# Fills behind the preparation's loads, four half steps gathered early, three row buffers and eight on-chip half steps in the last layer of a graph network

### Which function is being tuned?

```python
dst = minimum((100000 * uniform(50000) ** 2).astype(int32), 99999)   # then sorted, src with it

# first layer: relational, 16 edge types made of 8 basis matrices
h = maximum(layernorm(x), 0)
W = einsum('rb,bio->rio', w_comp, weight)
msg = einsum('ni,rio->rno', h, W)[etypes, src]
x = x + segment_sum(msg, dst, 100000) + h_bias

# second part: encoder and two layers of means over neighbours
h = maximum(layernorm(x), 0)
g = leaky(h @ enc_w + enc_b)                       # leaky(v) = v if v >= 0 else 0.1 v
for l in range(2):
    agg = segment_sum(g[src], dst, 100000) * inv_deg
    g = leaky(agg @ lin_l_w[l] + lin_l_b[l] + g @ lin_r_w[l])
return x + g
```

### Which lines change?

- Preparation. The sorted destinations and the two columns of row ends are loaded ahead of the edge types, which wait for the destinations; the row ends are now issued by ACT. Two fills rather than four are issued before these loads, after the vector engine's set-up. Eleven rather than fourteen fills lie in the preparation, and those that SP issues wait for the edge types. Four half steps rather than three are gathered. The one-hot matrix of the edge types is made earlier in the vector chain, and the coefficient matmuls start before the turned columns.
- Relational pass. The counting of fills stands behind the first half step's statistics on the vector engine (the functions between are only moved). `RING` is renamed `X_RING` there, its value stays 6.
- Layer 1. Three gather buffers rather than two; the carry of a tile runs one tile later, and so does what follows it; the last eight half steps' means stay in SBUF, mostly in tensors that are no longer used, so they are neither spilled nor read back, and their scatters wait only for the rows.

```diff
-    FILLS_EARLY = 4
-    FILLS_MIDDLE = 14
-    AHEAD = 3
-    RING = 6
+    FILLS_EARLY = 2
+    FILLS_MIDDLE = 11
+    AHEAD = 4
+    X_RING = 6
...
-                    dve.wait_ge(s_bias_row, DMA)
-                    nc.vector.tensor_copy(fill_rows[:].rearrange("p (j f) -> p j f", f=P),
-                                          bias_row[:].unsqueeze(1).to_broadcast([P, FILL // P, P])).then_inc(s_filler, 1)
-
-                    dve.wait_ge(s_dst, 3 * DMA)
-                    link(nc.vector.tensor_tensor(down[:], nxt[:], cur[:], ALU.is_lt))
-                    nc.vector.reduce_sum(downs[0:100, :], down[:], AX.X).then_inc(s_downs, 1)
...
+                    dve.wait_ge(s_dst, 3 * DMA)
+                    link(nc.vector.tensor_tensor(down[:], nxt[:], cur[:], ALU.is_lt))
+                    nc.vector.reduce_sum(downs[0:100, :], down[:], AX.X).then_inc(s_downs, 1)
                     dve.wait_ge(s_total, 1)
                     link(nc.vector.tensor_copy(unsorted[:], total[:]))
+                    dve.wait_ge(s_bias_row, DMA)
+                    nc.vector.tensor_copy(fill_rows[:].rearrange("p (j f) -> p j f", f=P),
+                                          bias_row[:].unsqueeze(1).to_broadcast([P, FILL // P, P])).then_inc(s_filler, 1)
...
                 @block.scalar
                 def _(act):
+                    by_row = dst_s.rearrange("(r k) -> r k", k=ROW)
+                    with nc.allow_non_contiguous_dma(reason="one destination of each row"):
+                        act.dma_start(prev_col[1:ROWS, :], by_row[0:ROWS - 1, ROW - 1:ROW]).then_inc(s_edge, DMA)
+                        act.dma_start(succ_col[0:ROWS - 1, :], by_row[1:ROWS, 0:1]).then_inc(s_edge, DMA)
+                    act.wait_ge(s_dst_rows, DMA)
                     for g in range(GROUPS):
...
                 @block.sync
                 def _(sp):
                     sp.dma_start(src_i[0:ROWS, :], src_s.rearrange("(r k) -> r k", k=ROW)).then_inc(s_src, DMA)
-                    by_row = dst_s.rearrange("(r k) -> r k", k=ROW)
-                    sp.dma_start(dst_i[0:ROWS, :], by_row).then_inc(s_dst_rows, DMA)
-                    with nc.allow_non_contiguous_dma(reason="one destination of each row"):
-                        sp.dma_start(prev_col[1:ROWS, :], by_row[0:ROWS - 1, ROW - 1:ROW]).then_inc(s_edge, DMA)
-                        sp.dma_start(succ_col[0:ROWS - 1, :], by_row[1:ROWS, 0:1]).then_inc(s_edge, DMA)
+                    sp.dma_start(dst_i[0:ROWS, :], dst_s.rearrange("(r k) -> r k", k=ROW)).then_inc(s_dst_rows, DMA)
+                    sp.wait_ge(s_typ, GROUPS * DMA)
                     for m in range(FILLS_EARLY, FILLS_MIDDLE):
                         wait_filled(sp, m - 2)
                         if m == FILLS_MIDDLE - 4:
@@ -512,6 +513,11 @@
                     link(nc.vector.tensor_scalar(is_node[:], here[:], float(N), None, ALU.is_lt))
...
+                    link(nc.vector.tensor_copy(own[:, 0, :], own_i[:]))
+                    link(nc.vector.tensor_tensor(own[:, 1, :], own[:, 0, :], ident[:], ALU.mult))
+                    link(nc.vector.reduce_sum(own_type[:], own[:, 1, :], AX.X))
+                    dve.wait_ge(s_typ, GROUPS * DMA)
+                    nc.vector.tensor_scalar(onehot[:], typ_b[:], own_type[:], None, ALU.is_equal).then_inc(s_one, 1)
                     dve.wait_ge(s_back, 1)
                     link(nc.vector.tensor_copy(carry_col[:], carry_back[:]))
                     link(nc.vector.tensor_scalar(firsts[:], first[:], carry_col[:], None, ALU.max))
...
-                    link(nc.vector.tensor_copy(own[:, 0, :], own_i[:]))
-                    link(nc.vector.tensor_tensor(own[:, 1, :], own[:, 0, :], ident[:], ALU.mult))
-                    link(nc.vector.reduce_sum(own_type[:], own[:, 1, :], AX.X))
-                    dve.wait_ge(s_typ, GROUPS * DMA)
-                    nc.vector.tensor_scalar(onehot[:], typ_b[:], own_type[:], None, ALU.is_equal).then_inc(s_one, 1)
                     for k, col in enumerate((dst_c, kept_c, inv_c, run_c)):
                         keep_column(k + 1, col)
...
-                    pe.wait_ge(s_ready, 1)
-                    for k in range(1, 4):
-                        turn(k)
-                    pe.wait_ge(s_run, 1)
-                    pe.wait_ge(s_col, 1)
-                    turn(4)
-
                     pe.wait_ge(s_comp, GROUPS * DMA)
                     pe.wait_ge(s_one, 1)
                     for t in range(GT):
+                        if t == 3 * TILES_IN_BANK:
+                            pe.wait_ge(s_ready, 1)
+                            for k in range(1, 4):
+                                turn(k)
+                            pe.wait_ge(s_run, 1)
+                            pe.wait_ge(s_col, 1)
+                            turn(4)
                         n, at = t // TILES_IN_BANK, t % TILES_IN_BANK * (GROUPS * B)
...
-                gat = buf("gat", [P, 2, HALF, WIDE])
+                RING = 3
+                gat = buf("gat", [P, RING, HALF, WIDE])
                 act_gat = buf("act_gat", [P, 2, HALF, P]) if l else gat
                 rows = buf("rows", [P, 2, HALF, P])
                 run_b = buf("run_b", [P, 2, HALF * P], U8)
@@ -1488,18 +1489,25 @@
                 sums = buf("sums", [P, HALF, P])
                 sum_ps = [bank(f"sum_ps{i}") for i in range(2)]
                 row_ps = [bank(f"row_ps{i}") for i in range(2)]
-                s_gathered = [[psem(f"gathered{q}{j}") for j in range(HALF)] for q in range(2)]
+                s_gathered = [psem(f"gathered{g}") for g in range(RING)]
                 s_added = [[psem(f"added{q}{j}") for j in range(HALF)] for q in range(2)]
                 s_runb = [psem(f"run_b{q}") for q in range(2)]
                 s_same, s_open, s_leaked = psem("same_made"), psem("open_made"), psem("leaked")
                 s_summed, s_carried, s_rowed = psem("summed"), psem("carried"), psem("rowed")
                 s_rows, s_start = psem("rows_ready"), psem("carry_zeroed")
+                assert HALVES % 2 == 0
                 s_mixed, s_node_mixed = psem("gathered_pairs_added"), psem("node_pairs_added")
                 if l:
                     s_spilled = [psem(f"spilled{q}") for q in range(2)]
                     s_back = [psem(f"back{q}") for q in range(2)]
                     pairs = buf("pairs", [P, WALK, NB, 2 * P])
+                    KEPT = 8
                     late = buf("late", [P, 2, HALF, P])
+                    kept_more = buf("kept_rows", [P, 2, HALF, P])
+                    idle = [coef[:].rearrange("p t b -> p (t b)")[:, k * HALF * P:(k + 1) * HALF * P] for k in range(3)]
+                    idle += [fill_rows[:, k * HALF * P:(k + 1) * HALF * P] for k in range(2)]
+                    idle += [w_basis[:].rearrange("p b o -> p (b o)")[:, 0:HALF * P]]
+                    kept_rows = [a.rearrange("p (j f) -> p j f", f=P) for a in idle] + [kept_more[:, k, :, :] for k in range(2)]
                     s_late = [[psem(f"late{q}{j}") for j in range(HALF)] for q in range(2)]
 
                 node_done = buf("node_done", [P, 2, WALK, BLOCK])
@@ -1708,15 +1716,12 @@
                                            channel_multiplier=0).then_inc(s_limits, 1)
 
                         def gather(m, j):
-                            q, t = m % 2, m * HALF + j
-                            if m >= 2:
-                                if not l:
-                                    pool.wait_ge(s_summed, tile(m - 2, j))
-                                elif j == 0:
-                                    pool.wait_ge(s_mixed, m - 1)
+                            g, t = m % RING, m * HALF + j
+                            if m >= RING and j == 0:
+                                pool.wait_ge(s_mixed, m - RING + 1)
                             nc.gpsimd.indirect_dma_start(
-                                gat[:, q, j, :], None, source,
-                                bass.IndirectOffsetOnAxis(ap=src_c[:, t:t + 1], axis=0)).then_inc(s_gathered[q][j], DMA)
+                                gat[:, g, j, :], None, source,
+                                bass.IndirectOffsetOnAxis(ap=src_c[:, t:t + 1], axis=0)).then_inc(s_gathered[g], DMA)
 
                         def put(rows_, t, done_):
                             nc.gpsimd.indirect_dma_start(
@@ -1729,9 +1734,13 @@
                                 for j in range(HALF):
                                     pool.wait_ge(s_late[q][j], use(m - 2, q))
                                 pool.sem_inc(s_final, 1)
-                            pool.wait_ge(s_back[q], use(m, q))
+                            if m < KEPT:
+                                pool.wait_ge(s_rows, tile(edges, HALF - 1))
+                            else:
+                                pool.wait_ge(s_back[q], use(m - KEPT, q))
                             for j in range(HALF):
-                                put(late[:, q, j, :], edges * HALF + j, s_late[q][j])
```

(97 more changed lines are left out.)

### Where does the old version spend its time?

How to read it: one execution, slowest core, us unless ns; L and a number is a source line. 1 busy time by engine, 2 the same in 40 slices (tenths; PEclk the granted TensorE clock), 3 DMA queues, 4 the chain that set the end, 5 groups by cost and what they waited for, 6 DMA issues and landing times. The chain is left out here.

```text
span 4291.4 us, 57693 instructions
## 1 busy us (share of the span) xinstructions
PE 2723.1 (63%) x13942; PEld 1989.1 (46%) x13942; DVE 2955.2 (69%) x8326; ACT 1886.0 (44%) x4979; POOL 2484.8 (58%) x2364
## 2 busy tenths in 40 slices
PE   2777787878788577777777777756777777000000
PEld 2444444444445355565555565646677777000000
DVE  4677777777778567766776776767777877455555
ACT  1444444444446466666666666653444444000000
POOL 3555555555554455555555555556666664577765
PEclk9899999999999788888888888888999999555555
DMA  9766666665221566666666666648999998899998
GB/s 273 285 200 199 188 203 187 204 186 165 67 61 60 197 205 199 204 200 204 200 204 203 198 205 205 197 124 279 315 314 326 331 319 296 349 415 414 414 412 334
DMA packets 666118, 1023.72 MB, mean 239 GB/s; under 512 B 73925, under 2 KB 406599, under 8 KB 659362
## 3 DMA queue, kind: packets, MB, share of 16 engines
q1 hardware_dynamic: 488250, 556.86, 40.8%
q10 hardware_dynamic: 96002, 290.97, 17.6%
q0 software_dynamic: 81536, 172.20, 13.3%
HBM read 538.61 MB, written 489.50 MB: 240 GB/s over the span
## 5 line engine op out<-in xcount | busy, mean ns | idle before, releaser
L973 PE MATMUL y_ps_rel<-w_basis,ht_rel 128*128 128x512 f32 x1568 | 816.8, 648 | 10.5 <-DVE two_rel L842 10.5
L1111 POOL DMA_INDIRECT base_and_means<-rows_node,odd_c x392 | 412.1, 1051 | 524.3 <-DVE rows_node L1412 434.4
L703 POOL DMA_INDIRECT agg<-rows_rel,put_c x392 | 399.8, 1020 | 457.2 <-ACT rows_rel L927 394.4
L1717 POOL DMA_INDIRECT gat_l<-base_and_means,src_c x392 | 474.7, 1211 | 260.4 <-DVE act_gat_l L1822 156.6
L1722 POOL DMA_INDIRECT means<-late_l,put_c x392 | 425.1, 1084 | 231.7 <-issue 128.1
L1270 ACT ACTIVATE h_node<-base_node,shift_node,rstd_node 128x128 f32<-128x128 f32 x1176 | 501.2, 485 | 1.6 <-issue 1.6
L842 DVE SCALAR_TENSOR_TENSOR two_rel<-y_ps_rel,coef,two_rel 128x128 f32<-128x128 f32 x1568 | 445.3, 344 | 69.6 <-DVE two_rel L842 30.2
L1102 POOL DMA_INDIRECT term_node<-agg,src_c x392 | 390.6, 997 | 132.7 <-issue 119.6
L369 POOL DMA_INDIRECT gat_rel<-in_x_dram,src_c x392 | 379.5, 968 | 143.2 <-issue 108.1
L1205 PE MATMUL g_ps_node<-ht_node,w_enc 128*128 128x512 f32 x392 | 262.3, 756 | 295.5 <-ACT ht_node L1280 264.6
L842 DVE SCALAR_TENSOR_TENSOR two_rel<-y_ps_rel,coef,part_rel 128x128 f32<-128x128 f32 x784 | 238.2, 346 | 234.4 <-ACT part_rel L912 217.0
(11 more groups left out here) (175 smaller groups left out, 6170.5 us busy)
## 6 DMA issues: line engine op xcount, KB each, us to landing
pairs_l<-base_and_means SPq DMA_DIRECT2D x196, 512.0 KB
base_and_means<-zero_row SPq DMA_DIRECT2D x49, 1024.0 KB
means<-zero_row SPq DMA_DIRECT2D x49, 1024.0 KB
first_node<-in_x_dram SPq DMA_DIRECT2D x196, 256.0 KB
term_node<-agg SPq DMA_DIRECT2D x196, 256.0 KB
x<-base_node SPq DMA_DIRECT2D x196, 256.0 KB
base_and_means<-done_node SPq DMA_DIRECT2D x196, 256.0 KB
z<-node_done_l ACTq DMA_DIRECT2D x196, 256.0 KB
```

What stands on the lines that cost most here:

```text
L703: nc.gpsimd.indirect_dma_start(agg, bass.IndirectOffsetOnAxis(ap=put_c[:, t:t + 1], axis=0), rows[:, q, j, :], None).then_inc(s_scattered[ ...
L973: nc.tensor.matmul(y_ps[(q + j) % 2][:, c * 512:(c + 1) * 512], ht[:, q, j, :], w_basis[:, 4 * c:4 * c + 4, :], start=True, stop=True).the ...
L1111: nc.gpsimd.indirect_dma_start(pair.rearrange("n (k f) -> (n k) f", k=2), bass.IndirectOffsetOnAxis(ap=odd_c[:, t:t + 1], axis=0), rows[:, ...
L1717: nc.gpsimd.indirect_dma_start(gat[:, q, j, :], None, source, bass.IndirectOffsetOnAxis(ap=src_c[:, t:t + 1], axis=0)).then_inc(s_gathered ...
```

### How long did it take before?

| | us |
|---|---|
| median of 3 runs | 4305.61 (4295.01 to 4341.09) |
| time of the profiled execution | 4293.17 |
| its span in the profile | 4291.4 |
| busy: PE, DVE, POOL, ACT | 2723.1, 2955.2, 2484.8, 1886.0 |
| DMA over the span | 1023.72 MB, mean 239 GB/s |

### What happened to the run time?

The kernel needs nearly the same time, 0.45% less.

The changed kernel takes 4280.0 us (median; 4264.51 to 4299.58), the kernel before 4298.3 us (4289.68 to 4341.09; 28 runs of each). The ratio is 0.9955, with a 95% interval of 0.9942 to 0.9967: 18 us faster, where 63 us were forecast. The span of the profiled execution went from 4291.4 to 4270.4 us.

The account below looks back on a forecast made before the run. The prediction took transfers to nearly set the pace of layer 1's loop and DMA to bound the final stage. Its terms, 20 + 11 + 15 + 9 + 8 = 63 us, taken from 4305.6, gave 4243 us, between 4200 and 4284.

Parts of the forecast that it names:

- a loop that was to gain 26 us: Loop of layer 1: 11 us from eight spills fewer, 15 us from the third buffer and the later carry.
- 37 were counted: Preparation and the two stretches after the loop of layer 1: gains of 20, 8 and 9 us.
- The start of the sum: Whole kernel: 4305.6 us as the time before the change, from which the 63 us were taken.
- putting the row ends ahead of the edge types saves about 20 us to the end: Preparation: row ends about 25 us earlier; with the one-hot matrix waiting for types, 20 us gained, lasting to the end.
- transfers nearly set the pace of the loop in layer 1: Loop of layer 1: DMA share 0.95 at 328 GB/s, PE and DVE busy 156 and 157 of 200 us.
- the 11 us for eight spills fewer in the loop: Loop of layer 1: eight spills of 459 KB, 3.67 MB at 328 GB/s, no longer made, saving 11 us.
- The 15 us from the third buffer and the later carry: Loop of layer 1: both together win a quarter of the remaining slack, 8% of some 730 us: 15 us.
- the final stage gains from reading less back: Final stage, taken as bound by DMA at 414 GB/s: eight half steps less to read back, 3.67 MB, 9 us.
- 8 us between loop and final stage: From the loop of layer 1 to the first scatter and load of means: 8 us saved without spill and read-back.
- The way to a slower kernel that the forecast named: Deeper gathers delay node loads and stores; layer 1's loop grows 60 us, whole 4333 us; chance 0.04 for slower by over 1%.
- The 15 us that the relational pass was to pay for the moved fills: Relational pass, in the slower case ending at 4333 us: moved fills cost 15 us; chance 0.04 for slower by over 1%.

### Why the gain was less than a third of the forecast

The main cause: the change makes the carry of each tile in layer 1 (the vector instruction that adds to a tile's sums what the tile before it left of an open run) one tile later, with the steps that follow it, and so its loop became longer, with the clock of PE at half rate more often. The kernel gained 18 us (4298.3 to 4280.0) instead of 63, because a loop that was to gain 26 us lost 24 (739.8 to 763.8 us in the profiled executions). With the carry and what follows it alone put back, the changed kernel took 4250.3 us, 0.9904 of the kernel before instead of 0.9955, which is 22 us. 48 of the 56 half steps of that loop fell from 655.8 to 625.9 us, and the granted clock rose from 0.87 to 0.94.

That the loss comes by way of the clock is supported by a run, but not isolated. With 588 further matmuls on PE in that loop, whose results are overwritten, the clock rose to 0.99, the loop of the changed kernel fell from 763.8 to 735.9 us, and the kernel took 4251.4 us, 17 us less by its ratio of 0.9915 (its interval and that of the change, 0.9886 to 0.9945 and 0.9942 to 0.9967, just touch). So with the clock up the later carry cost nothing there: the loop is no longer than the 746.6 us with the carry put back. It is also not bound by the amount of PE's work. But the matmuls may have shifted waits too, and no run added them to the kernel with the carry put back, so what they gain without the later carry is open.

Nor does the clock's record hold the whole loss. Of the 48 half steps, 25 lie wholly at full recorded clock after the change, and they took 13.38 us on average; 14 did so before, with 12.38, and 43 with the added matmuls, with 12.41. So by this record part of the loss lies outside the low stretches, and the trace shows a stall ahead of a fall. The windows of the changed kernel around one fall (busy time and count of PE, PE's weight loads, DVE, ACT and POOL, the granted clock, DMA share, GB/s):

```profile
3281.00:3301.00 20.00, 15.43 (x121) 13.97 (x119) 15.29 (x28) 8.51 (x20) 15.55 (x14) 1.00 0.92 318
3301.00:3308.00 7.00, 4.84 (x22) 4.72 (x23) 4.23 (x8) 2.76 (x7) 1.23 (x1) 0.53 0.81 229
3308.00:3329.00 21.00, 16.26 (x127) 14.83 (x126) 15.48 (x27) 9.19 (x22) 15.19 (x14) 0.99 0.95 323
```

The clock goes from 2.4 GHz to 1.2 GHz for most of the middle one: 22 matmuls in 7 us, some 3 per us, where 121 in 20 us, 6 per us, stand ahead of it. The timeline of the changed kernel around the fall shows what PE and its readers did:

```profile
3293.28 0.39 PE L1938 MATMUL row_ps_l<-w_l,sums_l 128*128 128x128 f32 x2
...
3295.03 0.60 PE L1564 MATMUL ht_ps_l<-ident,node_done_l 128*128 128x128 f32 x4
...
3297.22 0.37 ACT L1885 ACTIVATE rows_l<-row_ps_l,inv_c 128x128 f32<-128x128 f32 x1 [2.85 <-DMA agg<-rows_rel,put_c]
...
3298.61 0.35 DVE L1845 SCALAR_TENSOR_TENSOR sums_l<-open_l,sums_l,sum_ps_l 128x128 f32<-128x128 f32 x1 [3.09 <-DMA x<-base_node]
...
3302.16 0.60 ACT L1572 ACTIVATE ht_l<-ht_ps_l 128x512 f32<-128x512 f32 x1 [4.08 <-remote]
...
3303.16 0.77 PE L1938 MATMUL row_ps_l<-w_l,sums_l 128*128 128x128 f32 x2 [3.65 <-ACT rows_l L1885]
```

ACT and DVE stood idle for 3 us until results of PE came, and then ACT for 4.08 us more. By the program `ht_l`, which it took at 3302.16 us, waits only for PE; its matmuls are recorded at 3295.03, seven microseconds earlier. So PE's wait of 3.65 us for ACT goes back to late results of PE itself. Whether PE was already slow there, ahead of the recorded fall, or stood still is not settled. The waits of PE and ACT from 2920 to 3640 us, two of the kernel before, then two after:

```profile
PE sum_ps_l L1920 <- DVE act_gat_l L1825: 68.3, 52, 2.7
PE row_ps_l L1928 <- ACT rows_l L1875: 36.8, 59, 1.5
```

```profile
ACT ht_l L1572 <- remote: 79.6, 25, 4.9
PE row_ps_l L1938 <- ACT rows_l L1885: 68.4, 39, 4.9
```

Before the change PE's largest wait was for the leaky step at the head of a half step, 68.3 us. After it PE waits as long, 68.4 us instead of 36.8, for rows that ACT has yet to take out of PSUM. For 25 of ACT's waits for `ht_l`, 79.6 us in all, the profile finds no record of PE that ends them ("remote"). With the added matmuls there are 32 of these from 2920 to 3600 us, 70.6 us in all, at a high clock, so late results alone do not tell a falling clock.

With those matmuls, PE busy for 446 of 500 us instead of 384, the clock of that stretch was 0.99 instead of 0.87. The Trainium skill, page "TensorE: Matmul & The Clock Gate", section "What's actually happening", says that "the default state is throttled, and activity releases the throttle". This pair of runs agrees. Why this order of work brings the clock down more often than the old one, which left PE about as busy (384 us in 500 after the change, 388 before it), is not settled.

The measured 4280.0 us still lies inside the forecast's range of 4200 to 4284, and that is luck more than insight. The preparation and the two stretches at the end gained 45 us where 37 were counted, and the loop missed its term by 50. The start of the sum, 4305.6 us from three runs, was also 7 us above the 4298.3 of 28 runs.

Point by point:

- That the loads in the preparation held up the vector chain, and that putting the row ends ahead of the edge types saves about 20 us to the end, was right: 19.4 us at the start of layer 1, and with layer 1 left as before the kernel took 4264.9 us against 4293.0, 18 to 38 us less by the interval. The course was not as thought: the chain's new wait is 22.54 us for the edge types, only 10.6 us were won at the start of the relational pass, and the rest by the end of its first half step.
- That transfers nearly set the pace of the loop in layer 1 was wrong, and it is the step that failed. It was read from a DMA share of 0.95. But that share tells little of the rate: it stood at 1.06 in a stretch of the preparation with 121 GB/s and at 1.03 in the final stage with 414. The waits told it rightly: of 741 us before the change the vector engine waited 5.5 for gathers and 112.6 for PE. What held the loop was the exchange between PE, ACT and DVE, and the sum had no term for PE's clock, though its own row has it at 0.94. When this exchange became slower, the transfers fell with it, from 328 to 306 GB/s. The Trainium skill, page "Perfetto Trace Analysis", section "Identifying the Most-Contended Engine", advises against occupancy for DMA; the 121 and 414 GB/s at full share agree.
- So the 11 us for eight spills fewer in the loop did not come. With all 56 half steps spilled again the loop took 768.6 us against 763.8; with the carry in its own turn and two gather buffers it took 743.3 against 735.7. In the last eight half steps, from which the spills were taken, the differences are 0.9 and 3.3 us.
- The 15 us from the third buffer and the later carry had the wrong sign. With two buffers the 48 half steps stayed at 655.6 us (655.8 with three), so the buffer is worth nothing there. The later carry costs 30 us in these half steps (655.8 against 625.9), and 26 with two buffers (655.6 against 630.0).
- That the final stage gains from reading less back was right, and mis-sized. Its rate stayed at 414 GB/s, and the largest wait of its vector engine after the change is for loads of means, 211.1 us in total, which fits a stage bound by transfers; no run set it apart. Forecast were 8 us between loop and final stage and 9 us in it, 17 in all; measured were 9.7 and 16.1, 25.8 in all. With all half steps spilled again the stretch from the last carry to the end grew again, from 618.1 to 642.0 us. Of the 16.1 us, 9.2 came by the 57th scatter, the first that is read back; what shortened the rest beyond the eight reads was not tried.
- The way to a slower kernel that the forecast named, deeper gathers that delay node loads, did not happen either: the loop grew, but with two buffers it was as long, 762.3 us. The 15 us that the relational pass was to pay for the moved fills did not come: its last carry was 21.3 us earlier.

### What carries over to other kernels?

Before a transfer is called the limit, look at who waits for it: here a DMA share of 0.95, with 5.5 us of 741 spent waiting for gathers, was no limit. In a loop where PE and other engines wait for each other in turn, a new order of the work has to be judged by the granted clock too, since here a fall from 0.94 to 0.87 went with a loop 24 us longer. Useless matmuls in the gaps are a cheap test whether the clock is what is missing, though they can shift waits as well. And one part of a change can hide what the others bring: the preparation and the kept means without the later carry and the third buffer took 4249.8 us, 0.9905 of the kernel before.

### What did the runs show of the hardware that was not expected?

- More work on PE made a kernel faster: 588 matmuls of 96x512 bf16 added to a loop of 764 us shortened it to 736 us (one execution each), with the granted clock at 0.99 instead of 0.87.
- PE's records can run ahead of its results. In the changed kernel a pair of row matmuls is recorded at 3293.28 us for 0.39 us, and ACT, free from 3294.4 on, could take its rows only at 3297.22, four microseconds before the clock's recorded fall at 3301. Here the stall ahead of the fall had to be read from the engines that wait for PE, not from PE's own rows.
